# An adaLN transformer block with routed experts: expert rows carry the residual, results leave by plain scatters, last tiles overlap

## The chip, the cores and the metric

The kernel runs on one core of one Trainium2 chip. The metric is the device time of one execution in microseconds; the time before is the median of three runs.

## The reference

Sixteen batches of 512 tokens, 128 wide, go through attention with 16 heads and then through a feed-forward part in which each token has one of 32 experts beside a shared one. Both parts are modulated by six vectors per batch.

```
mod = (silu(c) @ wmod).reshape(16, 6, 1, 128)
sa, ca, ga, sb, cb, gb = (mod[:, k] for k in range(6))
ga, gb = (sign(g) * max(abs(g), 0.25) for g in (ga, gb))
h = layernorm(x) * (1 + ca) + sa
x = x + ga * attention(h)                    # 16 heads of 8, q and k rms-normed, softmax over 512 keys
h = layernorm(x) * (1 + cb) + sb             # 8192 tokens
logits = h @ gate_w                          # 32 experts
top, expert = max(logits), argmax(logits)
routed = down[expert](silu(gate[expert](h * sigmoid(top))) * up[expert](h * sigmoid(top)))
shared = shared_down(silu(shared_gate(h)) * shared_up(h))
out = x + gb * (shared + routed)             # all float32; inner width 256
```

## The kernel before

Each engine has a program of its own, and semaphores order them; nothing is scheduled by a tool, so the order of the code is the order on the engine. T is 4 (a batch is 4 tiles of 128 tokens), D 128, E 32, NB 16, N 512.

**The attention stage** is a loop over batches (`attend` in each engine's program). One batch has 32 slots (`PAIRS`); in each TensorE makes a pair of score tiles (L1220), ScalarE takes their exponential (L551) into `arena`, and TensorE multiplies them with the values (L1231, in every second slot). The slots also carry the rest: the projections of the batch after, and the "c" work of the batch before, which is its output projection, the residual `z`, the second layer norm, and then the following. `c_copy_hT` on ScalarE (L569) leaves the normed tokens transposed in `tT`; four logit matmuls (`c_logit`, L1265) stand in slots 17 and 18, one ahead of the values group of slot 17 and one behind it. `c_route` and `c_find_place` on VectorE (L850 to L872, with `c_count` of TensorE, L1270 to L1278) give each token a place in a table of rows in DRAM, `expert_rows`. Two experts share a region of it: one fills it upward, the other from the far end downward. `c_make_rows` and `c_scatter` on GpSimd (L470 to L490) write the token's row there: its input scaled by the sigmoid, the gate vector gb, and the token's number, 2 x 128 + 4 = 260 words. `c_ffn_step` and `c_downs` (TensorE, L1280 to L1300), `c_ffn_tanh` (ScalarE, L584) and `c_ffn_act` (VectorE, L878, L881) are the shared feed-forward, in four steps of two halves. `c_shared` (VectorE, L884 to L889) adds it to `z`, and SyncE's `store_z` (L368 to L373) writes `z` to `out`.

**The join.** The "c" work of the last batch has no attention beside it. The table of expert tiles is computed there too, on VectorE with three pairs of small matmuls (L1029 to L1071, L1365 to L1376): for each tile the first row, `t_row_i`, and the expert, `t_exp_i`, which engines load into registers (L398, L1396). Tiles have 128 rows, and the last tile of an expert reaches beyond its tokens, so 128 rows behind each expert's last token are written with a row of zeros whose token number lies out of bounds (`pad_regions`, L324 to L330). SyncE writes 16 of these, ScalarE and GpSimd 8 each, each with an address loaded into a register (L327).

**The expert stage.** 80 tiles in 10 rounds of R = 8. A tile is one load of 128 rows by SyncE (`load_tile`, L407 to L413) into `mx[r]`, and then, in a pipeline over several tiles: transpose (L1390), copy on ScalarE, gate and up matmul (`m_gate_up`, L1404, 512 wide), tanh on ScalarE (L633), two products on VectorE (`m_activate`, L1081, L1085), transposes (L1411), a copy on VectorE (`m_copy_hT`, L1091), the down matmuls (L1418), the product with gb on VectorE into one of four output buffers `m_y` (`m_scale`, L1098; the buffers are `o_tok`), and the scatter by GpSimd to the tokens' rows of `out` (`scatter_tile`, L515 to L521). That scatter adds to what lies there. The token numbers are copied out of the row by ScalarE (`m_copy_id`, L640). A scatter starts when its result is there, and `m_scale` of four tiles later waits until that scatter is done:

```
dve.wait_ge(m_out[r % RY], out_count(t))
v.tensor_tensor(m_y[r % RY], m_y_bank[r % 2][:, 0:D], mx[r][:, D:2 * D], ALU.mult)
```

Of the kernel before, what the change touches and what calls it, by code (L numbers as in the profile page):

```python
# [29 lines left out]
ALU = mybir.AluOpType  # L30
# [19 lines left out]
ROW = 2 * D + 4  # L50
ROW_ID = 2 * D
# [34 lines left out]
def layer(nc, x, Wq, Wk, Wv, Wo, qn_w, kn_w, gate_w, sg_w, su_w, sd_w, rg_w, ru_w, rd_w, c, wmod, out):  # L86
    ctx = ExitStack()
    with ctx:
# [3 lines left out]
        def sem(name):  # L92
# [30 lines left out]
        first_tile = sb("first_tile", [1, E])  # L123
# [3 lines left out]
        pad_rows = sb("pad_rows", [128, ROW])  # L127
# [44 lines left out]
        tmp_c = sb("tmp_c", [128, T, D])  # L172
        stats_c = sb("stats_c", [128, T, 6])
# [31 lines left out]
        t_exp = sb("t_exp", [1, TABLE])
# [3 lines left out]
        pad_at = sb("pad_at", [1, E])  # L209
        pad_at_i = sb("pad_at_i", [1, E], I32)  # L210
# [6 lines left out]
        mx = [stack_words[:, i * ROW:(i + 1) * ROW] for i in range(R - 1)] + [hT[:, 0:ROW]]  # L217
# [19 lines left out]
        wT_ps, wT_done, cmax_step, dummy_out = map(sem, ("wT_ps", "wT_done", "cmax_step", "dummy_out"))  # L237
# [15 lines left out]
        c_ffn_ps, c_tanh, c_ffn, c_down, c_z, c_sum = map(sem, ("c_ffn_ps", "c_tanh", "c_ffn", "c_down", "c_z", "c_sum"))  # L253

        t_ps, t_step, pad_out, pad_out_pool = map(sem, ("t_ps", "t_step", "pad_out", "pad_out_pool"))
        m_in = [sem(f"m_in{i}") for i in range(R)]
        m_out = [sem(f"m_out{i}") for i in range(RY)]
        z_out = sem("z_out")
        m_xT_ps, m_xT_sb, m_id_ready, m_gu, m_tanh, m_act, m_hT_ps, m_hT_sb, m_y_ps, m_y_sb = map(
            sem, ("m_xT_ps", "m_xT_sb", "m_id_ready", "m_gu", "m_tanh", "m_act", "m_hT_ps", "m_hT_sb", "m_y_ps", "m_y_sb"))  # L260
# [5 lines left out]
        CONSTANTS = 15  # L266
        W_LOADS = 16 * 6
        FFN_SLOTS = (18, 20, 22, 24)
        STACK_SLOTS = (26, 27, 28, 29)
        LOGIT_SLOTS = (17, 18)  # L270
        PROJECT_SLOTS = (2, 4, 6, 9)
        KEYS_SLOTS = (20, 22)

# [3 lines left out]
        PAD_SP, PAD_ACT, PAD_POOL = (0, 16), ((16, 20), (20, 24)), (24, E)  # L277
        AHEAD = 3
        PADS = 4
        PAD_STEP, TABLE_STEPS = 4, 23  # L280

        block = ctx.enter_context(nc.Block())

# [1184 lines left out]
```

## Time and profile before

| | |
|---|---|
| median of 3 runs | 987.08 us (986.96 to 987.7) |
| the profiled execution | 988.72 us, of which the span of the trace is 986.9 |
| TensorE matmuls busy | 865.6 us, 88% of the span |
| ScalarE busy | 663.0 us, 67% |
| VectorE busy | 657.2 us, 67% |
| GpSimd busy | 271.0 us, 27% |
| start: modulation, first batch's norm | 0 to 32 us |
| attention stage | 32 to 778 us |
| join | 778 to 822 us |
| expert stage | 822 to 987 us |

The busy shares are averages over stages that look very different, so they say little by themselves. The stages were cut at the places where the engines' work changes: the last exponential, the first transpose of the expert stage, the end of its first round.

### The profile page before, as it was taken

The page shows a single profiled execution, that of the slowest core. Times are in us where ns is not written, and L with a number is a line of the kernel's source. Part 1 is how long each engine was busy: PE and PEld are TensorE (multiplying, and loading weights), DVE is VectorE, ACT ScalarE, POOL GpSimd, SP SyncE. Part 2 cuts the span into 40 slices and gives each one's busy share as a digit, 9 for nine tenths or more (in the row PEclk, how much of TensorE's full clock was granted, in tenths as well). Part 3 has the DMA queues.
Part 4 walks back from the last instruction along what each step waited for, and adds up shares of the span by engine and source line. Part 5 has one row for each costly group of instructions (what it writes and reads, how often), then busy time and mean ns, then how long its engine had stood idle before and what let it go on. Part 6 is the DMA issues. An engine that isn't in the chain of part 4 may idle for free.

```text
span 986.9 us, 19692 instructions
## 1 busy us (share of the span) xinstructions
PE 865.6 (88%) x5894; PEld 391.7 (40%) x5895; DVE 657.2 (67%) x2196; ACT 663.0 (67%) x1044; POOL 271.0 (27%) x306
## 2 busy tenths in 40 slices
PE   3789999999999999999999999999999666999993
PEld 1223434343433333334334343434333243666662
DVE  8445868676776768585858686867655444777772
ACT  1487787878787878787878778787878402444440
POOL 1000202020202121221203020202021231888886
PEclk8589999999999999999999999999999957999996
DMA  3860011010101010101010000101010564566652
GB/s 112 267 206 7 23 29 39 12 46 5 50 1 50 1 50 2 50 6 45 17 34 23 29 23 28 40 11 45 2 45 1 178 194 117 102 105 103 102 99 30
DMA packets 58098, 57.43 MB, mean 58 GB/s; under 512 B 7632, under 2 KB 49632, under 8 KB 58000
## 3 DMA queue, kind: packets, MB, share of 16 engines
q1 hardware_dynamic: 41648, 40.78, 14.6%
q0 software_dynamic: 15024, 13.94, 7.6%
q10 hardware_dynamic: 1328, 1.47, 0.5%
q8 instruction: 53, 0.87, 0.4%
q14 instruction: 45, 0.37, 0.1%
HBM read 34.80 MB, written 22.40 MB: 58 GB/s over the span
## 4 chain that ended last, share of the span: by engine, by line
PE 60%; DVE 16%; issue 10%; ACT 9%; DMA 2%; SPq 2%; POOL 0%; DVEq 0%; ACTq 0%; POOLq 0%
PE pv L1231 16%; PE sc L1220 9%; PE sc L1404 7%; ACT arena L551 6%; PE ps_a L1165 5%; PE ps_c L1300 3%; PE ps_a L1181 3%; PE ps_c L1253 2%; DVE ffn_t L878 2%; PE pv L1411 2%; PE ps_a L1418 2%; PE ps_c L1418 1%; PE pv L1239 1%; PE ps_c L1265 1%; DVE ffn_h L881 1%
## 5 line engine op out<-in xcount | busy, mean ns | idle before, releaser
L551 ACT ACTIVATE arena<-sc 128x1024 f32<-128x1024 f32 x512 | 508.4, 1030 | 126.5 <-PE sc L1220 126.4
L1231 PE MATMUL pv<-arena,vx 128*16 128x512 f32 x2048 | 272.7, 604 | 0.8 <-ACT arena L551 0.8
L1220 PE MATMUL sc<-arena 32*128 32x512 f16 x1024 | 182.2, 388 | 21.5 <-ACT arena L551 15.9
L521 POOL DMA_INDIRECT out<-o_tok,m_id x80 | 123.6, 1544 | 48.0 <-DVE o_tok L1098 32.0
L1220 PEld LDWEIGHTS sc<-arena 32*128 32x128 f16 x1024 | 44.7, 91 | 224.5 <-issue 100.3
L465 POOL TENSOR_SCALAR rstd_c<-mv_c 128x4 f32<-128x4 f32 x16 | 4.9, 308 | 337.4 <-DVE mv_c L814 337.4
L1404 PE MATMUL sc<-wgu,qk_sq 128*128 x160 | 87.6, 630 | 0.0
L488 POOL DMA_INDIRECT expert_rows<-rows,place_i x64 | 65.3, 1021 | 46.3 <-DVE place_i L872 31.7
L633 ACT ACTIVATE qk<-sc 128x256 f32<-128x256 f32 x80 | 30.7, 384 | 53.5 <-PE sc L1404 33.8
L709 DVE TENSOR_TENSOR qk<-ps_a,wn_all 128x256 f32<-128x256 f32 x61 | 25.6, 420 | 57.7 <-ACT qk_sq L556 57.7
L1165 PE MATMUL ps_a<-wT,hT 128*128 128x384 f32 x122 | 57.1, 551 | 7.5 <-DVE hT L704 7.5
L762 DVE COPY arena<-ps_a 128x1024 f16<-128x1024 f16 x46 | 31.7, 689 | 44.8 <-PE ps_a L1181 44.8
L477 POOL TENSOR_SCALAR score<-score 128x4 f32<-128x4 f32 x16 | 3.1, 192 | 195.7 <-ACT score L580 195.7
L1292 PE MATMUL ps_a<-tT,sg_sb 128*128 128x256 f32 x128 | 46.5, 446 | 11.7 <-DVE ffn_h L881 11.7
L1231 PEld LDWEIGHTS pv<-arena,vx 128*16 128x16 f32 x2048 | 33.5, 94 | 57.6 <-issue 48.0
L1181 PE MATMUL ps_a<-ident_h,stack 128*128 128x128 f16 x368 | 29.2, 224 | 19.4 <-DVE stack L755 11.1
L1091 DVE COPY qk_sq<-pv 128x256 f32<-128x256 f32 x80 | 33.9, 424 | 17.4 <-PE pv L1411 15.2
L878 DVE SCALAR_TENSOR_TENSOR ffn_t<-ffn_t,ps_a 128x256 f32<-128x256 f32 x64 | 26.6, 416 | 24.1 <-ACT ffn_t L584 23.8
L584 ACT ACTIVATE ffn_t<-ps_a 128x256 f32<-128x256 f32 x64 | 24.6, 384 | 25.8 <-PE ps_a L1293 21.0
L789 DVE RECIPROCAL rec<-pv 128x16 f32<-128x16 f32 x64 | 16.0, 250 | 38.5 <-PE pv L1239 38.5
L556 ACT ACTIVATE qk_sq<-ps_a 128x256 f32<-128x256 f32 x61 | 23.7, 389 | 26.4 <-PE ps_a L1165 26.3
L1081 DVE SCALAR_TENSOR_TENSOR qk<-qk,sc 128x256 f32<-128x256 f32 x80 | 33.0, 412 | 12.8 <-ACT qk L633 10.2
(211 smaller groups left out, 1396.4 us busy)
## 6 DMA issues: line engine op xcount, KB each, us to landing
stack<-expert_rows SPq DMA_DIRECT2D x71, 130.0 KB, 2.1
mod_c<-mod_rows SPq DMA_DIRECT2D x16, 256.0 KB, 3.3
wgu<-in_L_ffn_routed_gate_w SPq DMA_DIRECT2D x1, 4096.0 KB, 16.9
wgu<-in_L_ffn_routed_up_w SPq DMA_DIRECT2D x1, 4096.0 KB, 28.3
out<-z SPq DMA_DIRECT2D x16, 256.0 KB, 3.7
expert_rows<-pad_rows SPq DMA_DIRECT2D x16, 130.0 KB, 4.0
mod_a<-mod_rows SPq DMA_DIRECT2D x15, 128.0 KB, 2.9
hT<-expert_rows SPq DMA_DIRECT2D x10, 130.0 KB
```

Of the source, the lines that this page charges most:

```text
L488: pl.indirect_dma_start(rows_dram, bass.IndirectOffsetOnAxis(place_i[:, t:t + 1].bitcast(U32), 0), rows[:, t, :], None, bounds_check=ALL_R ...
L521: pl.indirect_dma_start(out_rows, bass.IndirectOffsetOnAxis(m_id[r][:, :].bitcast(U32), 0), m_y[r % RY], None, bounds_check=TOKENS - 1, oo ...
L551: nc.scalar.activation(probs[s % NP], sc[s % 2][:, :], ACT.Exp, scale=c_reg).then_inc(exp_done, 1)
L878: v.scalar_tensor_tensor(ffn_t[:, j % 2, :], ffn_t[:, j % 2, :], 1.0, ps_a[:, 0:N // 2], ALU.add, ALU.mult)\
L1081: v.scalar_tensor_tensor(m_t[r % 2][:, :], m_t[r % 2][:, :], 1.0, sc[r % 2][:, 0:I], ALU.add, ALU.mult)\
L1091: v.tensor_copy(m_hT[r % 2][:, :], pv[1][:, 0:I]).then_inc(m_hT_sb, 1)
L1165: te.matmul(banks[t % len(banks)][:, 0:3 * D], hT[:, t * 128:(t + 1) * 128], wT[:, 0:3, :].rearrange("p w d -> p (w d)"), start=True, stop ...
L1181: last = te.transpose(ps[:, side, g, :], stack[:, side, t, g * HG:(g + 1) * HG, :] .rearrange("p h c -> p (h c)"), ident_h[:, :])
L1220: last = te.matmul(sc[s % 2][:, n * N:(n + 1) * N], qks[p][q, 1, g, t * 128:(t + 1) * 128], qks[p][q, 0, g, :], start=True, stop=True)
L1231: last = te.matmul(pv[g % 2][32 * j:32 * j + 16, :], vx[p][:, t, g * HG + j, :], probs[(2 * u + j // 2) % NP][:, j % 2 * N:(j % 2 + 1) * N ...
L1292: te.matmul(ps_a[:, 0:N // 2], sg_sb[:, k * 128:(k + 1) * 128], tokens, start=True, stop=True)
L1404: te.matmul(sc[r % 2][:, 0:2 * I], m_xT[r % 2][:, :], wgu[:, expert(r), :].rearrange("p o i -> p (o i)"), start=True, stop=True).then_inc( ...
```

## The change

Four things are changed together, and some code is only put in another form (slot numbers as named constants).

1. **The residual travels with the row.** A row of `expert_rows` has 3 x 128 + 4 = 388 words: input, gate vector, `z` with the shared part already added, number. `store_z` is gone. In the expert stage VectorE adds the row's `z` to its product (the new L1120, which waits for the product through `m_y_mul`), and the scatter to `out` no longer accumulates. A batch's row scatter waits for its `c_shared`, and follows `a_rstd_h` of the batch after next on GpSimd.
2. **The last tiles overlap.** An expert's last tile starts so that it ends at the last token, and rows that an earlier tile has done get 8192 added to their number (the table `skipped`, as ScalarE's bias), which puts them out of bounds. The 32 writes of zero rows in the join are gone. Only experts with fewer than 128 tokens read beyond theirs, so 128 rows at each end of each region are written once at the start, by two DMAs of 3.2 MB each on SyncE's queue and a small one. `pad_rows` now lies in `tmp_c`, and VectorE's first `c_residual` waits for these writes.
3. **The last shared feed-forward** has a PSUM bank for each of its four steps (`FFN_BANKS`), its products with `z` go tile by tile (`c_shared_last`), and each of the last four row scatters waits for its tile.
4. **Counts and logits.** `c_count` has five matmuls in place of 14. All four logits stand behind the values group of slot 17.

```diff
-ROW = 2 * D + 4
-ROW_ID = 2 * D
+ROW = 3 * D + 4
+ROW_GATE, ROW_Z, ROW_ID = D, 2 * D, 3 * D
...
+        pad_rows = tmp_c[:, :, :].rearrange("p t d -> p (t d)")[:, 0:ROW]
...
-        LOGIT_SLOTS = (17, 18)
+        LOGIT_SLOTS = (17, 17, 18, 18)
+        FFN_BANKS = (sc[0][:, 0:N], sc[0][:, N:], sc[1][:, 0:N], sc[1][:, N:])
...
+            sp.wait_ge(pool_const, CONSTANTS)
+            for at in (0, CAP - 128):
+                sp.dma_start(regions[at:at + 128, :, :], pad_rows.unsqueeze(1).to_broadcast([128, E // 2, ROW])).then_inc(pad_out, 16)
+            sp.dma_start(rows_dram[ALL_ROWS:, :], pad_rows).then_inc(pad_out, 16)
...
-                if not first:
-                    store_z(b.plus(-1))
...
-            sp.wait_ge(t_step, PAD_STEP)
-            pad_regions(sp, PAD_SP, pad_out)
             sp.wait_ge(t_step, TABLE_STEPS)
             first_rows = [tile_row(Step(r)) for r in range(AHEAD)]
-            sp.wait_ge(pad_out, 16 * PAD_POOL[0])
-            sp.wait_ge(pad_out_pool, 16 * (E - PAD_POOL[0]))
+            sp.wait_ge(pad_out, PADS_OUT)
...
             def c_scatter(b):
                 pool.wait_ge(c_place, b.at(4, 4))
                 pool.wait_ge(c_rows, b.at(3, 3))
+                if b.add < NB - 1:
+                    pool.wait_ge(c_z, b.at(2, 2))
                 alone(pool)
                 for t in range(T):
+                    if b.add == NB - 1:
+                        pool.wait_ge(z_last, t + 1)
+                        alone(pool)
...
                 pl.indirect_dma_start(out_rows, bass.IndirectOffsetOnAxis(m_id[r][:, :].bitcast(U32), 0),
-                                      m_y[r % RY], None, bounds_check=TOKENS - 1, oob_is_err=False, compute_op=ALU.add)\
+                                      m_y[r % RY], None, bounds_check=TOKENS - 1, oob_is_err=False)\
...
-                nc.scalar.copy(m_id[r][:, :], mx[r][:, ROW_ID:ROW_ID + 1].bitcast(I32)).then_inc(m_id_ready, 1)
+                nc.scalar.activation(m_id[r][:, :], mx[r][:, ROW_ID:ROW_ID + 1].bitcast(I32), ACT.Identity, bias=skipped[:, k])                    .then_inc(m_id_ready, 1)
...
             def c_residual(b):
+                if b.add == 0:
+                    dve.wait_ge(pad_out, PADS_OUT)
...
+            def c_shared_last(b, t):
+                dve.wait_ge(c_down, b.at(T, t + 1))
+                v.tensor_tensor(tmp_c[:, t, :], FFN_BANKS[t][:, 0:D], mod_c[:, 3, :], ALU.mult).then_inc(z_mul, 1)
+                dve.wait_ge(z_mul, t + 1)
+                v.tensor_tensor(rows[:, t, ROW_Z:ROW_Z + D], z[:, b.add * T + t, :], tmp_c[:, t, :], ALU.add).then_inc(z_last, 1)
...
             c_ffn_act(b, 0, FFN_BANKS)
+            c_ffn_act(b, 1, FFN_BANKS)
             c_find_place(b)
+            c_ffn_act(b, 2, FFN_BANKS)
+            c_ffn_act(b, 3, FFN_BANKS)
...
+                v.tensor_tensor(m_y[r % RY], m_y_bank[r % 2][:, 0:D], mx[r][:, ROW_GATE:ROW_GATE + D], ALU.mult)\
+                    .then_inc(m_y_mul, 1)
+                dve.wait_ge(m_y_mul, t.at(1, 1))
+                v.tensor_tensor(m_y[r % RY], m_y[r % RY], mx[r][:, ROW_Z:ROW_Z + D], ALU.add).then_inc(m_y_sb, 1)
...
             def m_downs(t, r):
                 pe.wait_ge(m_hT_sb, t.at(1, 1))
-                need(pe, m_y_sb, t.at(1, -1))
+                need(pe, m_y_mul, t.at(1, -1))
...
-            c_ffn_step(b, 0, None)
+            for j in range(FFN_STEPS - 1):
+                c_ffn_step(b, j, None, FFN_BANKS)
             c_count(b)
+            c_ffn_step(b, FFN_STEPS - 1, None, FFN_BANKS)
```

**The order on TensorE, slots 17 and 18 of an attention batch.** The values group is the row with `pv`, the logits are those with `gate_sb`, the scores those with `sc`. Before:

```order
L1259 MATMUL ps_c<-ident,h_c 128x128 x4
L1220 MATMUL sc<-arena 128x512 x4
L1265 MATMUL ps_c<-gate_sb,tT 128x32
L1231 MATMUL pv<-arena,vx 16x512 x4
L1265 MATMUL ps_c<-gate_sb,tT 128x32
L1220 MATMUL sc<-arena 128x512 x2
L1265 MATMUL ps_c<-gate_sb,tT 128x32 x2
L1292 MATMUL ps_a<-tT,sg_sb 128x256
L1293 MATMUL ps_a<-tT,su_sb 128x256
```

After, with the lines of the changed program:

```order
L1281 MATMUL ps_c<-ident,h_c 128x128 x4
L1242 MATMUL sc<-arena 128x512 x4
L1253 MATMUL pv<-arena,vx 16x512 x4
L1287 MATMUL ps_c<-gate_sb,tT 128x32 x2
L1242 MATMUL sc<-arena 128x512 x2
L1287 MATMUL ps_c<-gate_sb,tT 128x32 x2
L1317 MATMUL ps_a<-tT,sg_sb 128x256
L1318 MATMUL ps_a<-tT,su_sb 128x256
```

The first logit has moved behind the values group; nothing else has changed places.

**The order on TensorE in the join**, from the logits of the last batch on. The feed-forward steps are the pairs with `sg_sb` and `su_sb`, the count is the rows with `counts` and `onehot`. Before:

```order
L1265 MATMUL ps_c<-gate_sb,tT 128x32 x4
L1292 MATMUL ps_a<-tT,sg_sb 128x256
L1293 MATMUL ps_a<-tT,su_sb 128x256
L1275 MATMUL ps_c<-counts,ones_b 128x32
L1278 MATMUL ps_c<-onehot,before 128x32
L1275 MATMUL ps_c<-counts,ones_b 128x32
L1277 MATMUL ps_c<-onehot,ones_b 128x32
```

After:

```order
L1317 MATMUL sc<-tT,sg_sb 128x256
L1318 MATMUL sc<-tT,su_sb 128x256
L1317 MATMUL sc<-tT,sg_sb 128x256
L1318 MATMUL sc<-tT,su_sb 128x256
L1296 MATMUL ps_c<-counts,ones_b 128x128
L1298 MATMUL ps_c<-onehot,ones_b 128x96
L1298 MATMUL ps_c<-onehot,ones_b 128x64
L1298 MATMUL ps_c<-onehot,ones_b 128x32
L1300 MATMUL ps_c<-onehot,before 128x128
L1317 MATMUL sc<-tT,sg_sb 128x256
L1318 MATMUL sc<-tT,su_sb 128x256
```

Three steps of the feed-forward (the piece shows the last two) now stand ahead of the count, where one stood, and the fourth right behind it.

**The order on VectorE in a round of the expert stage**, one tile. `qk` holds the activations, `o_tok` the output buffers, `stack` the loaded rows. Before:

```order
L1080 REGISTER_ALU
L1081 SCALAR_TENSOR_TENSOR qk<-qk,sc 128x256
L1083 REGISTER_ALU
L1085 SCALAR_TENSOR_TENSOR qk<-qk,sc 128x256
L1091 COPY qk_sq<-pv 128x256
L1098 TENSOR_TENSOR o_tok<-ps_c,stack 128x128
```

After:

```order
L1099 REGISTER_ALU
L1100 SCALAR_TENSOR_TENSOR qk<-qk,sc 128x256
L1102 REGISTER_ALU
L1104 SCALAR_TENSOR_TENSOR qk<-qk,sc 128x256
L1110 COPY qk_sq<-pv 128x256
L1117 TENSOR_TENSOR o_tok<-ps_c,stack 128x128
L1120 TENSOR_TENSOR o_tok<-o_tok,stack 128x128
```

One more operation per tile, L1120, with both inputs in SBUF, behind the product that it needs.

## Rows read from the trace of the kernel before

**Rows 1.** Windows by stage: busy per engine, granted clock, DMA share, GB/s.

```profile
778.30:821.60 43.30, 18.92 (x85) 13.41 (x85) 19.30 (x76) 2.78 (x7) 11.72 (x18) 0.64 0.74 211
...
837.80:953.50 115.70, 112.01 (x577) 73.34 (x576) 90.45 (x257) 49.52 (x192) 96.41 (x64) 1.00 0.61 103
```

**Rows 2.** Source views of the two scatters: ns min/median/max, first and last start.

```profile
L521 POOL DMA_INDIRECT out<-o_tok,m_id x80: 1534/1542/1637, 833.1 to 979.3; - x80
...
L488 POOL DMA_INDIRECT expert_rows<-rows,place_i x64: 967/977/1280, 113.4 to 802.8; - x64
...
DMA to landing us min/median/max: 2.4/2.6/4.9
```

**Rows 3.** Chain that ended last, expert stage, first matmuls of tiles: start, us.

```profile
837.88 1.04 PE sc L1404 x2
...
852.23 1.03 PE sc L1404 x2
...
866.01 1.03 PE sc L1404 x2
...
966.35 1.02 PE sc L1404 x2
```

**Rows 4.** Timeline of VectorE, one tile: start, length, work, wait before it.

```profile
857.33 0.41 DVE L1081 SCALAR_TENSOR_TENSOR qk<-qk,sc 128x256 f32<-128x256 f32 x1
...
857.78 0.42 DVE L1085 SCALAR_TENSOR_TENSOR qk<-qk,sc 128x256 f32<-128x256 f32 x1
...
858.43 0.42 DVE L1091 COPY qk_sq<-pv 128x256 f32<-128x256 f32 x1 [0.23 <-PE pv L1411]
...
858.77 0.28 DVE L1098 TENSOR_TENSOR o_tok<-ps_c,hT 128x128 f32<-128x128 f32 x1
...
858.97 0.41 DVE L1081 SCALAR_TENSOR_TENSOR qk<-qk,sc 128x256 f32<-128x256 f32 x1
```

**Rows 5.** Source view of L862, then timelines of VectorE and GpSimd, one batch.

```profile
L862 DVE TENSOR_TENSOR place<-place,first_row x16: 277/880/965, 110.7 to 796.8; 128x128 f32<-128x128 f32 x16
...
488.69 1.70 DVE L755 TENSOR_TENSOR stack<-qk,stack 128x128 f16<-128x128 f32 x8
...
489.79 1.04 POOL L488 DMA_INDIRECT expert_rows<-rows,place_i  x1 [0.30 <-issue]
```

**Rows 6.** Timelines of TensorE and ScalarE around a batch's logits.

```profile
476.74 0.41 PE L1265 MATMUL ps_c<-gate_sb,tT 128*128 128x32 f32 x2 [0.35 <-ACT tT L569]
...
478.83 1.02 ACT L551 ACTIVATE arena<-sc 128x1024 f32<-128x1024 f32 x1 [0.30 <-PE sc L1220]
```

**Rows 7.** Chain from 795 to 822 us; its end; DMA issues of the page.

```profile
by line: SPq L330 31.2%; SPq L327 20.0%; issue 18.5%; DMA stack<-expert_rows 7.6%; SPq L398 4.9%; DVE top_f L850 3.7%; SPq L326 2.4%; PE pv L1390 1.8%; DVE ffn_h L881 1.6%; DVE ffn_t L878 1.3%; DVE place_f L869 1.1%; DVE onehot L852 1.1%; D
...
821.58 0.49 PE pv L1390
...
stack<-expert_rows SPq DMA_DIRECT2D x71, 130.0 KB, 2.1
```

**Rows 8.** Timelines of TensorE, VectorE and GpSimd in the join.

```profile
792.34 1.20 PE L1292 MATMUL ps_a<-tT,sg_sb 128*128 128x256 f32 x2
...
795.68 0.21 PE L1275 MATMUL ps_c<-counts,ones_b 128*128 128x32 bf16 x1 [1.29 <-DVE onehot L852]
...
797.77 0.17 DVE L872 CAST place_i<-place_f 128x4 int32<-128x4 f32 x1
...
798.82 1.11 POOL L488 DMA_INDIRECT expert_rows<-rows,place_i  x1 [3.55 <-DVE place_i L872]
...
810.98 3.55 PE L1300 MATMUL ps_c<-sd_sb,ffn_h 128*128 128x128 f32 x16 [3.11 <-DVE ffn_h L881]
```

**Rows 9.** Timeline of TensorE, the last tile's down matmuls.

```profile
972.08 1.22 PE L1418 MATMUL ps_c<-arena,qk_sq 128*128 x4 [0.20 <-DVE o_tok L1098]
```

**Rows 10.** Timelines of SyncE and VectorE at the start.

```profile
36.78 0.43 SPq L380 DMA_DIRECT2D wgu<-in_L_ffn_routed_gate_w  x1
...
76.00 1.13 DVE L689 SCALAR_TENSOR_TENSOR h_a<-z,mv_a,mod_a 128x128 f32<-128x128 f32 x4
```

More of the change, by code:

```diff
@@ L322, in later_rounds @@
                 eng.end_ifs()
-        def pad_regions(eng, experts, done):
-            with eng.Fori(experts[0] // PADS, experts[1] // PADS) as i:
-                _, ats = nc.values_load_multi_w_load_instructions(pad_at_i[0:1, bass.ds(i * PADS, PADS)], engines=(eng.engine,),
-                                                                  min_val=0, max_val=ALL_ROWS)
-                for at in ats:
-                    eng.dma_start(rows_dram[bass.ds(at, 128), :], pad_rows[:, :]).then_inc(done, 16)
         def batches(attend):
@@ L501, in attend @@
                     c_make_rows(prev)
-                    c_scatter(prev)
                 if later > 1:
                     a_rstd_h(b.plus(2))
+                if not first:
+                    c_scatter(prev)
             batches(attend)
@@ L997, in attend @@
                 if first:
+                    table_constants()
                     dve.wait_ge(x_rest, 16)
@@ L1074, in _ @@
-            for j in range(2, FFN_STEPS):
-                c_ffn_act(b, j)
-            c_shared(b)
+            v.tensor_copy(e_end[:, :], pv[0][0:E, 0:1]).then_inc(t_step, 1)
+            v.tensor_tensor(e_start[:, :], pv[0][0:E, 0:1], e_tiles[:, :], ALU.subtract).then_inc(t_step, 1)
+            v.tensor_scalar(t_last_round[:, :], pv[0][0:1, 128:129], -1.0, None, ALU.add).then_inc(t_step, 1)
+            dve.wait_ge(t_step, 6)
+            v.tensor_scalar(at_row[:, :], tile_iota[:, :], e_start[:, :], 128.0, ALU.subtract, ALU.mult).then_inc(t_step, 1)
@@ new lines, in _ @@
+            v.tensor_scalar(t_last_round[:, :], t_last_round[:, :], R.bit_length() - 1, None, ALU.arith_shift_right)\
+                .then_inc(t_step, 1)
+            dve.wait_ge(t_step, 11)
+            v.scalar_tensor_tensor(at_row[:, :], own_dir[:, :], tile_base[:, :], own[:, :], ALU.add, ALU.mult).then_inc(t_step, 1)
+            dve.wait_ge(t_step, 13)
+            dve.wait_ge(t_skip, 1)
+            v.tensor_tensor(repeated[:, :], repeated[:, :], own[:, :], ALU.mult).then_inc(t_skip, 1)
@@ new lines, in _ @@
+            v.tensor_scalar(own_dir[:, :], own[:, :], tile_dir[:, :], None, ALU.mult).then_inc(t_skip, 1)
+            dve.wait_ge(t_ps, 3)
+            v.tensor_scalar(t_row_i[:, :], pv[1][0:1, 0:TABLE], float(ALL_ROWS), None, ALU.add).then_inc(t_step, 1)
+            v.tensor_copy(t_exp_i[:, :], pv[1][0:1, 128:128 + TABLE]).then_inc(t_step, 2)
+            dve.wait_ge(t_skip_ps, 1)
+            v.tensor_scalar(skipped[:, :], ps_c[:, 0:TABLE], lane[:, :], 127.0 / 2, ALU.mult, ALU.add).then_inc(t_skip, 1)
@@ L1316, in attend @@
                     scores(b, p, s)
-                    if not first and s in LOGIT_SLOTS:
-                        c_logit(prev, 2 * LOGIT_SLOTS.index(s))
                     if s % 2 and s > 1:
@@ L1415, in m_downs @@
                 pe.wait_ge(m_hT_sb, t.at(1, 1))
-                need(pe, m_y_sb, t.at(1, -1))
+                need(pe, m_y_mul, t.at(1, -1))
+                if t.reg is None and t.add == 1:
+                    pe.wait_ge(t_skip, 6)
                 for k in range(IK):
```

288 lines of the change are left out of this document (146 added, 142 removed).

## Prediction

> **What bounds the kernel now.** I read the kernel by its stages first [rows 1], then the engine that is fullest in each stage, then the chain of waits at each join. The attention stage, 32 to 778 us, is a dense weave of TensorE, ScalarE and VectorE. Then come three stretches that the change touches more.
>
> The join, 778.3 to 821.6 us: TensorE is busy 18.92 of 43.3 us, at a mean granted clock of 0.64 of 2.4 GHz, so for most of it at the lower level, 1.2 GHz [rows 1]. By the chain of waits, the part from 795 us on is SyncE's: 31.2% of it are the zero-row writes it issues, 20.0% the register loads for their addresses, and TensorE's first transpose of the expert stage begins at 821.58 [rows 7]. Shared feed-forward, scatter and table are all done long before that.
>
> The expert stage: in the nine rounds from 837.8 on TensorE is busy 112.01 of 115.70 us, which looks like the bound, but GpSimd has 96.41 us in 64 scatters [rows 1]. All 80 accumulating scatters take 1.542 us each, and start on average (979.3 - 833.1) / 79 = 1.851 us apart [rows 2]: 0.31 us of gap. TensorE from the second round's first matmul to the last tile's: (966.35 - 837.88) / 71 = 1.81 us a tile [rows 3]. In an early round, when the scatters had not yet piled up, 8 tiles took 866.01 - 852.23 = 13.78 us, 1.72 a tile [rows 3]. So GpSimd sets the pace, through the waits for a free output buffer, and TensorE lies 0.1 us a tile below it.
>
> **Term 1, the attention stage.** Two of four logit matmuls stood ahead of a values group, where TensorE waits 0.35 us for the copied tT; after that ScalarE waits 0.30 us for the next scores [rows 6]. The values group needs only exponentials that precede the copy on ScalarE; put first, it fills the wait. ScalarE's exponential can then start up to 0.30 us earlier, and the feed-forward's tanh queued behind it too, which VectorE is waiting for. 15 batches x 0.30 = 4.5 us. Bounds: nothing, if a later wait of the batch takes it back; 15 x 0.35 = 5.3. I take 4.5, since VectorE and TensorE hand the work to each other without a pause for the rest of that stretch. Five count matmuls in place of 14 have the same 448 columns and stand where TensorE next waits for VectorE: nothing, up to 0.2 us a batch. The row scatter now follows the shared output, about 10 us later in a batch, and the wait for it stands behind the rstd work that others need: nothing queues behind it until the next batch's c_rstd_h. The z store's disappearance frees a queue that nobody waited for.
>
> **Term 2, the join.** Gone: 32 zero-row writes with their address loads. New on the path: the last scatters carry z, so they follow the feed-forward. On the clock of before: the feed-forward's first matmul starts at 792.34, and a step of two such gate and up parts takes 2.0 us at the lower level of the clock (1.20 for one [rows 8], overlapped a little). The count stands behind three steps, so at 798.4, or about 797 if the clock rises meanwhile; it started at 795.68 and its place was ready at 797.77 + 0.17, 2.26 us after [rows 8]: now 799.3 to 800.7. Two activation pairs of VectorE follow, 4 x 0.42 [rows 4], 801.0 to 802.4. The down matmuls took 3.55 us for sixteen [rows 8], a quarter is 0.9, or half that at full clock; the first tile's multiply and add (0.32 + 0.20 by the pitches in [rows 4]): z of the first tile at 802.0 to 803.8, middle 802.9, and the others within the scatters' own pitch. The first scatter starts 0.88 us after what releases it (797.94 to 798.82 [rows 8]); three more at 0.977 + 0.31 = 1.29 [rows 2]; landing 2.6, at most 4.9 [rows 2] (I take 3.0); 0.2 for SyncE; the tile's load 2.1 [rows 7], I take 2.4 for 388 words in place of 260. Sum: 802.9 + 0.9 + 3.9 + 3.0 + 0.2 + 2.4 = 813.3, against 821.58: **8.3 us**. Bounds: 802.0 with 2.6 and 2.1 is 811.7, a gain of 9.9; 803.8 with 4.9 and 2.6 is 816.3, 5.3. The table (some twenty small steps of VectorE, two matmul pairs, three register loads of SyncE) ends within the scatters' 7 us; without that cover it would cost about 2.
>
> **Term 3, the rounds.** A plain scatter should cost what the row scatter costs, the only plain one here: 0.977 against 1.542 [rows 2]. The pitch is then 1.29, under TensorE's. Bounds: 0.97 and, if the accumulate is not what makes it dear, 1.54. The next in line is VectorE, which gains an add per tile. Its pitches now [rows 4]: 0.45 from the first activation op to the second (dependent: 0.41 + 0.04), then a wait until 858.43, 0.34 from copy to scale, 0.20 from scale to the next tile. Without the wait the second activation takes the copy's 0.34. With the add, dependent on the scale, 0.28 + 0.04 = 0.32 more: 0.45 + 0.34 + 0.34 + 0.32 + 0.20 = 1.65 us. TensorE's own pitch within a round is 1.64 (VectorE follows it tile by tile there, and 0.45 + 0.65 + 0.34 + 0.20 = 1.64). So both become nearly equal, and the 0.23 us of VectorE's idle time are what pays for the add. With the 0.7 us by which the early round exceeds eight tiles (13.78 - 8 x 1.64), I take 13.9 a round (8 x 1.65 + 0.7), eight rounds and seven tiles at 1.65: 111.2 + 11.6 = 122.8, against 128.47: 5.7. Tile loads of 1552 B a row come later by the add and land later; there are about 1.5 us of slack, with a stall at the first round's turn; I give 0.5 back: **5.2 us**. Bounds: 13.6 a round (VectorE and TensorE in step) 8.1; rounds at 14.8, a loss of about 1.6. Two more edits go with this one. The token ids take a bias on ScalarE, which is busy 49.52 of 115.70 us [rows 1]: nothing. The down matmuls' wait for a free bank is for the scale as before, not for the add: nothing.
>
> **Term 4, the end.** The last tile's down matmuls end at 972.08 + 1.22 [rows 9]. Scale and add, 0.6, then the scatters left over: with a pitch of 1.29 against four results within 3 us, one and a half of them: the last starts at about 975.7, against 979.3 [rows 2]: **3.6 us**. Bounds 2.5 and 5.
>
> **Term 5, the start.** 6.4 MB of padding rows go through the queue ahead of the second batch's modulation rows and the expert weights, which were issued at 36.78; their first reader behind it is at 76.00 [rows 10]. At the join's mean of 211 GB/s [rows 1] they take 30 us: 67, and with a landing of 3 us 70. Hidden, with 6 us to spare. VectorE's first residual waits for the padding too, since it lies in tmp_c, and comes after that reader. One more constant on GpSimd: 0.2 us lost.
>
> Sum: 4.5 + 8.3 + 5.2 + 3.6 - 0.2 = 21.4. The profiled execution took 988.72 us: 967.3. It lies 1.64 above the median of the runs, 987.08, so for the median **965.7 us**.
>
> **A rule that speaks against it.** VectorE's two-SBUF-input op is where the rows and a rule must be weighed. VectorE's add of place and first_row, both in SBUF, took between 277 and 965 ns, with a median of 880; the eight subtractions of L755, also of two SBUF inputs, took 1.70 us, 0.21 each, while a batch's row scatters were running [rows 5]. So such an op can be held up for 0.6 us, but not by scatters, and I count the add at its 0.32. The Trainium skill, "SBUF — State Buffer", section "Who interferes with whom", says that a VectorE op with two SBUF inputs and a GpSimd instruction that reads SBUF exclude each other, and that the second fully waits. A scatter reads its indices from SBUF; by that rule the new add would wait for it, and the sum would be that of rival C. The rows of L755 don't agree with it for a scatter.
>
> **The rivals.**
> A, the accumulate is not the price, 1.54 stays. For it: the two scatters differ in their row size and their tables too. Against: each has 128 rows and a bounds check, and the dearer one has the shorter rows. GpSimd then works 1.851 x 80 from its first scatter as before, and the end moves by terms 1, 2 and 5 alone: 12.6, 974.5 us. Chance 0.07.
> B, VectorE becomes the bound clearly: branch, registers and waits make its round 14.5. Then term 3 is about 0: 971 us. For it: sums of pitches leave no air. Chance 0.15.
> C, slower: the add is held up by the scatter beside it as the add of place is, by 880 - 277 = 0.6 us. VectorE's tile is then 1.65 + 0.6 = 2.25; 72 tiles lose 0.44 each against 1.81, 32 us, the first round and the end some 4: 971 + 36 = 1007 us. It decides from 2.03 us a tile on, where the 16.2 us of terms 1, 2, 4 and 5 are used up over 72 tiles (1.81 + 0.22). Against: L755. Chance 0.05, of which 0.01 where the two cancel.
> D, the padding is slow (150 GB/s, 43 us): it ends at 80, and with the landing VectorE's centering of 76 is 6 us late, and the transposes behind it too: 972. For it: these are writes to 16 regions far apart. Against: the join's mean was held back by SyncE's issuing, so the queue can do more. Chance 0.08.
> E, the attention stage gives its 0.30 back in each batch, at the next scores: 970. Chance 0.14.
> The forecast has 0.51, its own range 962 to 968.
>
> The range goes down to the better bounds of terms 1 to 4 (0.8 + 1.6 + 2.9 + 1.4 = 6.7 below: 959, and I take 958) and up to 975, which takes in A, B, D and E; C and sums of two of them lie outside. About 2 us, 0.2%, is what a measurement can tell from no change. From the cases: slower 0.04 and same 0.01 (both C), faster 0.95.
>
> **What would show it.** The first transpose of the expert stage near 809 (813 less term 1), with the zero-row issues gone from the chain; scatters of 1.0 us there, GpSimd with idle time waiting for VectorE; rounds of 13.9 with VectorE's wait for the transposes gone; the 0.35 us wait of the logits gone and the batch 0.3 shorter. It is wrong if the scatters still take 1.54, if the add takes more than 0.3, or if the batches keep their length.

## The result and the profile after

The changed kernel takes 971.82 us (median of 4 runs, 970.63 to 974.37) against 987.39 for the kernel before on the same chip: a ratio of 0.9843, 95% interval 0.9821 to 0.9866. That is 15.6 us faster. The forecast was 965.7 in a range of 958.0 to 975.0, so the time lies inside the range, 6 us above the forecast. The profiled execution took 970.63 us, with a span of 968.9; it is the fastest of the four, and the profiled one of before, 988.72, was above its median. A second trace of the changed kernel (in the table: "again", the experiment e7 below) shows which differences belong to the change.

| from the traces, us | before | changed | changed, again | forecast of the difference |
|---|---|---|---|---|
| start to the first batch's transposes of normed tokens | 100.31 | 96.22 | 100.22 | +0.2 |
| a batch of the attention stage (mean of the first 13) | 46.89 | 46.36 | 46.36 | -0.30 (-4.5 in all) |
| last batch's transposes to the expert stage's first | 32.76 | 25.06 | 24.69 | -8.3 |
| first gate and up matmul to the second round's | 15.05 | 14.61 | 14.49 | |
| a round, mean of the eight that follow | 14.47 | 14.77 | 14.70 | about -0.6 (-5.2 with the last seven tiles) |
| the last round's first tile to its last | 12.71 | 13.78 | 13.68 | |
| last tile's gate and up matmul to the last scatter's start | 13.04 | 10.37 | 10.28 | -3.6 |
| last scatter's start to the span's end | 7.65 | 9.04 | 9.04 | 0 |

So the attention stage gave more than forecast and the join nearly what was forecast, while the rounds, from which 5 us were expected, became slower, and the stretch behind the last scatter grew. First the windows of the changed kernel that answer to [rows 1]: the join from its transposes on, and eight rounds.

```profile
776.70:801.75 25.05, 15.16 (x63) 12.24 (x63) 12.90 (x59) 2.22 (x6) 5.43 (x7) 0.64 0.34 104
...
817.50:935.70 118.20, 116.44 (x578) 74.54 (x577) 104.92 (x320) 53.59 (x192) 62.82 (x64) 1.00 0.51 136
```

GpSimd fell from 96.41 to 62.82 us in 64 tiles, as it should, and VectorE rose from 90.45 to 104.92: with TensorE it is now the fullest engine. The source view of the new add, and the page's group of the scatter (answering to [rows 2]):

```profile
L1120 DVE TENSOR_TENSOR o_tok<-o_tok,stack x50: 291/292/294, 811.8 to 954.8; 128x128 f32<-128x128 f32 x50
```

```profile
L516 POOL DMA_INDIRECT out<-o_tok,m_id x80 | 78.7, 984 | 85.3 <-DVE o_tok L1120 57.5
```

A scatter takes 0.984 us in place of 1.542, and GpSimd now idles 85.3 us, 57.5 of them waiting for VectorE's add. VectorE's timeline of a tile and the start of the next, answering to [rows 4]:

```profile
871.51 0.41 DVE L1100 SCALAR_TENSOR_TENSOR qk<-qk,sc 128x256 f32<-128x256 f32 x1
871.96 0.42 DVE L1104 SCALAR_TENSOR_TENSOR qk<-qk,sc 128x256 f32<-128x256 f32 x1
872.30 0.42 DVE L1110 COPY qk_sq<-pv 128x256 f32<-128x256 f32 x1
872.63 0.28 DVE L1117 TENSOR_TENSOR o_tok<-ps_c,stack 128x128 f32<-128x128 f32 x1
872.95 0.29 DVE L1120 TENSOR_TENSOR o_tok<-o_tok,stack 128x128 f32<-128x128 f32 x1
873.16 0.41 DVE L1100 SCALAR_TENSOR_TENSOR qk<-qk,sc 128x256 f32<-128x256 f32 x1
873.61 0.42 DVE L1104 SCALAR_TENSOR_TENSOR qk<-qk,sc 128x256 f32<-128x256 f32 x1
874.24 0.42 DVE L1110 COPY qk_sq<-pv 128x256 f32<-128x256 f32 x1 [0.21 <-issue]
```

From one tile's first activation to the next one's it is 873.16 - 871.51 = 1.65 us with no gap. The tile after it already waits 0.21 ahead of its copy and takes 1.94 (the next first activation is at 875.10). Of the nine tiles from 867.89 to 884.55 us two took 1.64 or 1.65, the pitch of the forecast, and the others 1.70 to 2.32.

The logits, answering to [rows 6]: TensorE's timeline of a batch of the changed kernel.

```profile
467.74 0.40 PE L1242 MATMUL sc<-arena 32*128 32x512 f16 x4
468.07 1.05 PE L1253 MATMUL pv<-arena,vx 128*16 128x512 f32 x8
469.05 0.63 PE L1287 MATMUL ps_c<-gate_sb,tT 128*128 128x32 f32 x4
469.62 0.39 PE L1242 MATMUL sc<-arena 32*128 32x512 f16 x2
```

The wait is gone, and two logits stand together. The chain that ends the join, answering to [rows 7], no longer has a zero-row write:

```profile
796.09 0.25 DVE t_row_i L1087
796.34 0.18 DVE t_exp_i L1088
796.52 0.02 issue
796.54 0.48 SPq L397
...
799.15 2.55 DMA stack<-expert_rows
801.70 0.04 issue
801.75 0.49 PE pv L1416
```

It runs over the table (L1087), SyncE's three register loads of tile addresses (L397, 796.54 to 798.9) and the first tile's load of 2.55 us. The last row scatter started at 795.92, landed 2.6 us later, at 798.5, and lies beside that.

### The profile page after: what moved, and what is told of

Its sections match the earlier page's. It is cut to its first block, busy times and chain, and to the rows that moved or that the text cites. A ratio compares the mean times of both kernels' runs of the same rounds, so it can differ in the third digit from the quotient of the medians.

```text
span 968.9 us, 19321 instructions
## 1 busy us (share of the span) xinstructions
PE 858.3 (89%) x5753; PEld 387.9 (40%) x5754; DVE 676.3 (70%) x2287; ACT 666.2 (69%) x1044; POOL 220.9 (23%) x297
## 3 DMA queue, kind: packets, MB, share of 16 engines
q1 hardware_dynamic: 35168, 46.32, 17.3%
## 4 chain that ended last, share of the span: by engine, by line
PE 59%; DVE 17%; ACT 12%; issue 9%; DMA 1%; SPq 1%; POOL 0%; DVEq 0%; ACTq 0%; POOLq 0%
PE pv L1253 15%; ACT arena L545 10%; PE sc L1242 9%; PE sc L1430 8%; PE ps_a L1187 5%; PE ps_c L1326 3%; PE ps_a L1203 3%; PE ps_c L1275 2%; DVE ffn_t L878 2%; PE pv L1437 2%; PE ps_a L1446 2%; PE ps_c L1446 2%; PE pv L1261 1%; DVE ffn_h L881 1%; PE pv L1416 1%
## 5 line engine op out<-in xcount | busy, mean ns | idle before, releaser
L516 POOL DMA_INDIRECT out<-o_tok,m_id x80 | 78.7, 984 | 85.3 <-DVE o_tok L1120 57.5
L1317 PE MATMUL ps_a<-tT,sg_sb 128*128 128x256 f32 x120 | 41.6, 428 | 11.0 <-DVE ffn_h L881 9.6
L622 ACT COPY qk_sq<-pv 128x128 f32<-128x128 f32 x81 | 21.5, 266 | 34.6 <-PE pv L1416 28.8
L1261 PE MATMUL pv<-ident,oT 128*128 128x128 f32 x256 | 39.6, 277 | 2.1 <-ACT oT L569 0.7
L453 POOL TENSOR_SCALAR rstd_a<-mv_a 128x4 f32<-128x4 f32 x16 | 3.8, 239 | 164.8 <-DVE mv_a L672 164.8
```

The costliest lines, as they stand in the source:

```text
L516: pl.indirect_dma_start(out_rows, bass.IndirectOffsetOnAxis(m_id[r][:, :].bitcast(U32), 0), m_y[r % RY], None, bounds_check=TOKENS - 1, oo ...
L1261: last = te.transpose(pv[g % 2][:, t * 128:(t + 1) * 128], oT[g % 2][:, t * 128:(t + 1) * 128], ident[:, :])
L1317: te.matmul(ps[:, 0:N // 2], sg_sb[:, k * 128:(k + 1) * 128], tokens, start=True, stop=True)
```

## The experiments

Each was timed beside the kernel before, and a ratio is against that. One execution of either kernel can be some 4 us longer or shorter than another by its start (e7), so where a ratio leaves room, the stage in the trace decides.

**e1: no add.** The scattered rows are the products.

```diff
-                    .then_inc(m_y_mul, 1)
-                dve.wait_ge(m_y_mul, t.at(1, 1))
-                v.tensor_tensor(m_y[r % RY], m_y[r % RY], mx[r][:, ROW_Z:ROW_Z + D], ALU.add).then_inc(m_y_sb, 1)
+                    .then_inc(m_y_sb, 1)
...
-                need(pe, m_y_mul, t.at(1, -1))
+                need(pe, m_y_sb, t.at(1, -1))
```

> The changed kernel without VectorE's add of z per tile; the scattered rows hold the product alone, so the residual is missing from the output. Theory V (VectorE, filled by the new add, sets the pace of the rounds): its tile falls from about 1.65 us plus waits to 1.33, TensorE is next at 1.64, the eight rounds that took 14.77 us each fall to about 13.8, and with the end the kernel is 8 to 9 us faster than the changed one, some 963. Rival W (the wider tile loads, or TensorE itself, set the pace): rounds stay within 0.2 us of 14.77 and the time within 2 us of the changed kernel's.

966.19 us, 4 to 6 less than the changed kernel, ratio 0.9795 (0.9772 to 0.9818). Rounds of 14.00 us in place of 14.77 and 14.70; the last seven tiles 13.04 in place of 13.78 and 13.68. Theory V holds, in some two thirds of its size: 4 to 6 us where 8 to 9 were expected, rounds of 14.0 and not 13.8. The window of eight rounds, and VectorE's wait at the place where the add had been:

```profile
817.60:929.60 112.00, 110.07 (x578) 72.73 (x577) 88.47 (x257) 53.58 (x192) 62.87 (x64) 1.00 0.54 144
```

```profile
868.64 0.42 DVE L1104 SCALAR_TENSOR_TENSOR qk<-qk,sc 128x256 f32<-128x256 f32 x1
869.30 0.42 DVE L1110 COPY qk_sq<-pv 128x256 f32<-128x256 f32 x1 [0.23 <-PE pv L1435]
869.64 0.28 DVE L1117 TENSOR_TENSOR o_tok<-ps_c,stack 128x128 f32<-128x128 f32 x1
```

VectorE waits for TensorE's transposes in each tile again, which was the slack that the forecast spent on the add.

**e2: the logits in their old places.**

```diff
                     scores(b, p, s)
+                    if not first and s in (17, 18):
+                        c_logit(prev, 2 * (s - 17))
...
-                        for t in range(T):
-                            if s == LOGIT_SLOTS[t]:
-                                c_logit(prev, t)
+                        if s in (17, 18):
+                            c_logit(prev, 2 * (s - 17) + 1)
```

> The changed kernel with the logits in their old places: one ahead of the values group in slots 17 and 18, one behind. Theory P (TensorE is the attention stage's pace, so its whole stall comes back): a batch goes from 46.35 to 46.88 us, 8 us slower than the changed kernel. Rival S (only ScalarE's 0.30 us a batch counts, as in the prediction): 46.65 a batch, 4.5 us. Rival C (the gain came from the counts or the missing z store): nothing.

978.5 us, ratio 0.992 (0.990 to 0.9941): some 7 us slower than the changed kernel. A batch takes 46.90 us, that of before within 0.01. Theory P holds, S and C fall. TensorE around the logits:

```profile
473.25 0.40 PE L1242 MATMUL sc<-arena 32*128 32x512 f16 x4
474.00 0.41 PE L1287 MATMUL ps_c<-gate_sb,tT 128*128 128x32 f32 x2 [0.35 <-ACT tT L563]
474.34 1.05 PE L1253 MATMUL pv<-arena,vx 128*16 128x512 f32 x8
475.32 0.41 PE L1287 MATMUL ps_c<-gate_sb,tT 128*128 128x32 f32 x2
475.66 0.39 PE L1242 MATMUL sc<-arena 32*128 32x512 f16 x2
```

From the scores of slot 17 to those of slot 18 it is 2.41 us here and 469.62 - 467.74 = 1.88 in the changed kernel: 0.53. Of that, the scores' 0.33 to the next start leave 0.42 of waiting at the first logit; the other 0.11 is what two logits apart cost (0.34 to the next start, each) over two together (0.57).

**e3: the kernel before, with a plain scatter.** The residual, which `store_z` puts into the output, is then overwritten.

```diff
-                                      m_y[r % RY], None, bounds_check=TOKENS - 1, oob_is_err=False, compute_op=ALU.add)\
+                                      m_y[r % RY], None, bounds_check=TOKENS - 1, oob_is_err=False)\
```

> The kernel before with one word changed: the scatter to the output does not accumulate, so the residual is missing from the output. Theory G (GpSimd's 1.54 us per accumulating scatter set the pace of the rounds before): a scatter takes 0.98, a round falls from 14.5 to about 13.8 us, the results left over at the end go faster, and the kernel is 8 to 9 us faster, some 979. Rival T (TensorE set the pace, and the scatters only lay beside it): 2 to 3 us from the end alone, rounds as before.

980.68 us, ratio 0.9947 (0.9928 to 0.9966). A scatter takes 0.972 us, a round 13.92 in place of 14.47. Theory G holds for the rounds; the time fell by 5.8 us, less than its 8 to 9. The last scatter starts 8.97 us after the last tile's gate and up matmul, in place of 13.04. But from there to the end it is 9.71 us, in place of 7.65; no theory had that.

```profile
L521 POOL DMA_INDIRECT out<-o_tok,m_id x80: 967/972/1013, 830.9 to 968.5; - x80
```

```profile
835.60:947.00 111.40, 109.47 (x578) 72.47 (x577) 88.51 (x257) 46.70 (x192) 62.23 (x64) 1.00 0.38 108
```

With rows of 260 words this is 13.92 a round; e1, with 388 and no add either, has 14.00. So the wider loads cost at most some 0.1 us a round.

**e4: the copy of the transposed activations on ScalarE.**

```diff
-                v.tensor_copy(m_hT[r % 2][:, :], pv[1][:, 0:I]).then_inc(m_hT_sb, 1)
...
+            def tile(t, r, first=False):
                 m_copy_xT(t.plus(1), (r + 1) % R)
                 m_gate_tanh(t, r)
+                if not (first and r < 2):
+                    m_copy_hT(t.plus(-2), (r - 2) % R)
                 m_copy_id(t, r)
```

(`m_copy_hT` is now ScalarE's, with `nc.scalar.copy` and the same two waits; VectorE's own is gone.)

> The changed kernel with the copy of the transposed activations (0.42 us a tile) moved from VectorE to ScalarE, behind the tanh of a tile. Theory V: VectorE's tile falls to 1.31, ScalarE's rises to some 1.3, TensorE is next at 1.64: rounds of 13.8 to 14.0, 6 to 8 us faster than the changed kernel, some 964. Rival L (the chain of dependent steps over two tiles, not VectorE's fill, sets the pace): within 2 us of the changed kernel, or slower since the copy now waits behind the tanh.

961.65 us, ratio 0.9751 (0.9728 to 0.9773): 8.5 to 10 us faster than the changed kernel. Rounds of 13.79 us, the last seven tiles 12.21. Theory V holds. The window and VectorE's timeline:

```profile
821.80:932.10 110.30, 108.31 (x578) 72.05 (x577) 85.53 (x257) 65.01 (x256) 62.49 (x65) 1.00 0.55 146
```

```profile
869.36 0.29 DVE L1125 TENSOR_TENSOR o_tok<-o_tok,vx 128x128 f32<-128x128 f32 x1
869.88 0.42 DVE L1110 SCALAR_TENSOR_TENSOR qk<-qk,sc 128x256 f32<-128x256 f32 x1 [0.23 <-ACT qk L627]
...
871.52 0.42 DVE L1110 SCALAR_TENSOR_TENSOR qk<-qk,sc 128x256 f32<-128x256 f32 x1 [0.23 <-ACT qk L627]
```

A tile takes 871.52 - 869.88 = 1.64 us, the pitch that the prediction had read for TensorE, and VectorE waits 0.23 in each.

**e5: the last feed-forward in one bank.**

```diff
-            for j in range(FFN_STEPS - 1):
-                c_ffn_step(b, j, None, FFN_BANKS)
-            c_count(b)
-            c_ffn_step(b, FFN_STEPS - 1, None, FFN_BANKS)
+            c_ffn_step(b, 0, None)
+            c_count(b)
+            for j in range(1, FFN_STEPS):
+                c_ffn_step(b, j, None)
...
+            pe.wait_ge(exp_done, NB * PAIRS)
```

(VectorE's and ScalarE's parts likewise.)

> The changed kernel with the last shared feed-forward in one PSUM bank and its steps in the order of before (one ahead of the count, three behind it). Theory Z (with the zero-row writes gone, the way over z and the last scatters is the path of the join): the steps wait for each other again, the down matmuls start some 4 us later, and so do the scatters and the first transpose of the expert stage: 25.1 us from the normed transposes to it become 29, the time 4 us more. Rival Y (SyncE's zero-row writes were the whole join, and the feed-forward is covered by the table and the register loads): within 1 us.

977.73 us, ratio 0.990 (0.9883 to 0.9916). From the normed transposes to the expert stage's first it is 30.01 us in place of 25.06 and 24.69. Theory Z holds, 1 us larger than expected. (The time is 7.6 us above that of e7, measured together. Beside the join, the first round of the expert stage takes 15.19 us and the second 16.41 here, where the changed kernel has 14.61 and 14.49, and then 15.37 and 15.10.) The down matmuls of the changed kernel, then those of e5:

```profile
789.25 3.62 PE L1326 MATMUL sc<-sd_sb,ffn_h 128*128 128x128 f32 x16 [1.39 <-DVE ffn_h L881]
```

```profile
778.66 1.12 PE L1280 MATMUL ps_c<-ident,h_c 128*128 128x128 f32 x4 [6.09 <-DVE h_c L829]
...
789.07 1.22 PE L1316 MATMUL ps_a<-tT,sg_sb 128*128 128x256 f32 x2 [1.38 <-DVE ffn_h L881]
...
795.98 3.78 PE L1325 MATMUL sc<-sd_sb,ffn_h 128*128 128x128 f32 x16 [1.26 <-DVE ffn_h L881]
```

They start 17.3 us after the transposes here, 12.6 in the changed kernel. Of the join's 7.7 us, then, 2.75 (32.76 to 30.01) are left if the banks are taken away, and the banks with their order are worth 5, once the zero-row writes are gone. No run has the banks with the zero-row writes.

**e6: 14 count matmuls.** The loop of before in `c_count`.

```diff
-                te.matmul(o, ones_b[:, :], counts[:, :].unsqueeze(1).to_broadcast([128, T, E]), start=True, stop=False)
...
+                for t in range(T):
+                    o = ps_c[:, t * E:(t + 1) * E]
+                    te.matmul(o, ones_b[:, :], counts[:, :], start=True, stop=False)
+                    for u in range(t):
+                        te.matmul(o, ones_b[:, :], onehot[:, u, :], start=False, stop=False)
+                    last = te.matmul(o, before[:, :], onehot[:, t, :], start=False, stop=True)
```

> The changed kernel with the 14 count matmuls of before in place of five. Theory N (the next feed-forward step waits for VectorE anyway, so 0.24 us per batch is only waited elsewhere): a batch stays at 46.36 us, the time is unchanged. Rival M (TensorE is the pace, and these are 14 instructions on it): 0.24 a batch, 3.6 us slower.

972.61 us, ratio 0.9843 (0.9821 to 0.9866), beside 0.9827 (0.9808 to 0.9846) for the changed kernel (e7), measured together. A batch takes 46.361 us, as in the changed kernel. Theory N holds for the batch: there the counts are worth nothing. The medians lie 2.4 us apart, which is less than what the start can move.

**e7: the changed kernel again**, with no edit.

> The changed kernel once more, unaltered, for a second trace. Theory A (the 4 us by which the traces differ at 100 us are the chance of the clock at the start): batches of 46.36 and rounds of 14.6 to 14.8 us again, but the first batch's normed transposes anywhere from 96 to 100 us. Rival B (the change itself makes the start faster): 96 to 96.5 again.

970.18 us, ratio 0.9827 (0.9808 to 0.9846). Theory A holds: 100.22 us to the first normed transposes, as in the trace of before, where the first trace of the changed kernel had 96.22. The windows of the first and of this trace:

```profile
32.00:50.00 18.00, 14.21 (x76) 3.69 (x72) 6.21 (x24) 11.68 (x15) 1.36 (x2) 0.81 1.06 351
```

```profile
32.00:50.00 18.00, 14.42 (x62) 3.46 (x62) 5.83 (x23) 9.93 (x12) 1.36 (x2) 0.61 1.06 352
50.00:104.00 54.00, 49.15 (x339) 15.91 (x336) 32.08 (x107) 45.75 (x58) 3.19 (x5) 0.94 0.63 180
```

The mean granted clock from 32 to 50 us was 0.81 of full speed (2.4 GHz) in the one and 0.61 in the other, which was below full speed once more behind 50 us (0.94). The scores show when it rose from its lower level (1.2 GHz) to full speed: a pair takes 0.60 or 0.61 us ahead of that and 0.39 behind it, from 41.64 on in the first trace and from 46.20 on in this one. The trace of before is like this one: 0.61 at 43.92, 0.39 at 46.26.

```profile
41.64 0.39 PE L1242 MATMUL sc<-arena 32*128 32x512 f16 x2
```

```profile
43.91 0.60 PE L1242 MATMUL sc<-arena 32*128 32x512 f16 x2
...
46.20 0.39 PE L1242 MATMUL sc<-arena 32*128 32x512 f16 x2
```

The same program does either, and the work ahead of the rise is the same; the twelve traces of the two kernels and their variants reach the first normed transposes between 95.3 and 100.3 us.

**e8: e4 with one register load ahead.** 

```diff
-        AHEAD = 3
+        AHEAD = 1
```

> The kernel with the copy on ScalarE, and with it only one of three register loads of tile addresses ahead of the wait for the last row scatter. Theory T (the path of the join ends in the table and SyncE's register loads, and the scatters land a little earlier): the first transpose comes 0.5 to 1.0 us earlier, 24.2 us after the normed transposes in place of 25.0. Rival Q (the last scatter's landing sets it): no change at the first tile, and the next two tiles up to 0.8 us later.

960.84 us, ratio 0.9736 (0.9715 to 0.9757), not to be told from e4's by the times. In the trace both theories have a share. The first transpose comes 23.54 us after the normed ones, in place of 24.95 in e4, which is T and more; but the chain now goes over a scatter's landing, and the second tile's load lands at 803.65:

```profile
796.47 3.30 DMA expert_rows<-rows,place_i
799.76 0.02 issue
...
801.18 2.47 DMA stack<-expert_rows
803.65 0.04 issue
803.70 0.47 PE pv L1418
```

The second round starts 39.98 us after the normed transposes, in place of 40.67: 0.7 us are left, little more than the 0.5 by which the two traces of the changed kernel differ there (40.83 and 40.34). With three loads ahead the register loads end last, 0.4 us behind the scatters' landing; with one the scatters do.

**e9: the kernel before, with the copy on ScalarE.** The edit of e4 on the kernel before.

> The kernel before with the copy of the transposed activations moved from VectorE to ScalarE, as in the fastest version. Theory G (accumulating scatters at 1.85 us a tile are the pace of the kernel before, so that only the plain scatter lets a lighter VectorE count): rounds stay at 14.3 to 14.9 us, the time within 2 us of the kernel before. Rival V (VectorE was the pace before too): rounds of 13.8, 6 us faster.

984.33 us, ratio 0.9983 (0.997 to 0.9997). Rounds of 14.31 us on average: 13.8 to 14.1 at first, and 14.7 to 14.8 from the sixth round on, when the scatters, still 1.542 us each, have fallen behind. Theory G holds. VectorE had not been the pace before; the lighter VectorE pays only beside the plain scatter.

**e10: accumulating scatters, with the add.** 

```diff
-                                      m_y[r % RY], None, bounds_check=TOKENS - 1, oob_is_err=False)\
+                                      m_y[r % RY], None, bounds_check=TOKENS - 1, oob_is_err=False, compute_op=ALU.add)\
```

> The changed kernel with the scatters to the output accumulating again, with VectorE's add of the residual kept; the output then holds what lay there as well. Theory D (VectorE's 14.7 us a round and GpSimd's 1.85 x 8 = 14.8 are both limits, and each fills the other's gaps little): rounds of 14.8 to 15.2, up to 4 us slower there, and the 1.4 us between the last scatter's start and the end that the plain scatters had added are given back. Rival E (VectorE alone is the limit): rounds of 14.7, and 1 us faster than the changed kernel by the end. If the longer end does not come from the plain scatter, it stays at 9.05 us here.

973.03 us, ratio 0.9863 (0.9846 to 0.988). A scatter takes 1.555 us. Rounds of 15.01 us, and 7.31 us from the last scatter's start to the end, where the plain one has 9.04. Theory D holds: VectorE and GpSimd are both limits at nearly the same height, and the longer end belongs to the plain scatter.

## Why the prediction held and where it did not

**What bounded the kernel.** Right for the rounds: GpSimd's accumulating scatters set their pace before (e3, e9), and TensorE was next. (The 115.70 us of [rows 1] are eight rounds, not nine; nothing is worked out from that.) That SyncE's zero-row writes ended the join rests on the chain [rows 7], from which they are gone after the change; no run puts them back alone.

**Term 1, the attention stage: wrong in size.** 4.5 us were forecast, from the first batch's transposes to the last's it was 688.51 us before, 680.47 and 681.39 after, a gain of 7.1 to 8.0. The step that failed is "ScalarE's exponential can then start up to 0.30 us earlier": the gain was taken from ScalarE's wait, while TensorE's whole wait came off, 0.42 us at its starts, and 0.11 more since the logits stand together (e2). The upper bound of 15 x 0.35 left this second part out. That the counts bring nothing was right (e6), and for the reason given, since TensorE waits next: from its first count to the feed-forward step it takes 0.80 us with five matmuls and 0.81 with 14.

**Term 2, the join: right in the sum.** 8.3 us forecast, 7.7 to 8.1 measured. The path over z was costed well. The step that the table "ends within the scatters' 7 us" was off: the chain ends with the table and SyncE's register loads, level with the scatters' landing (e8). What the forecast did not say is how much the four banks carry: without them 2.75 us would have been left (e5).

**Term 3, the rounds: wrong.** 5.2 us forecast as a gain; from the second round's first tile to the last tile it was 128.46 us before, 131.95 and 131.30 after: a loss of 2.8 to 3.5. The scatter's price, the add's (0.29 us and a gap) and the tile of 1.65 on VectorE were all met. The step that failed is "I take 13.9 a round (8 x 1.65 + 0.7)". It lets VectorE at 1.65 and TensorE at 1.64 run side by side at their own pitches. The measured rounds are 14.7. With 0.32 us of slack on VectorE the round is 14.0 (e1), and with the copy off it 13.8 (e4), so it is slack on VectorE that was missing. That a short wait of one engine becomes a wait of the other where neither has slack is argued and not shown. Nor is the loss a matter of chance: from first activation to first activation, averaged over eight rounds, VectorE's tiles take 1.70, 1.65, 1.93, 1.70, 1.68, 1.91, 2.38 and 1.82 us in the first trace, and within 0.08 of that in the second. Tiles three and six lose 0.3 in nearly every round, and the turn of the loop (the step from one round's tiles to the next, at the last two) loses 0.9 where 0.7 was taken; what singles out those two tiles is open. The nearest rival is B, with its 14.5 a little low: it had VectorE's branch, registers and waits in the round, but VectorE's work fills only 104.92 of the 118.20 us. The chance of 0.15 was too small for two engines whose pitches came out 0.01 apart.

**The rule on two SBUF inputs.** The new add took 291 to 294 ns in all 80 tiles, so rival C did not come. The Trainium skill, "SBUF — State Buffer", section "Who interferes with whom", lets a VectorE op with two SBUF inputs contend with a GpSimd instruction that reads SBUF. Where a scatter is counted as one, as in the prediction, the trace does not agree: the add at 872.95 (0.29 us) lies inside the scatter of 872.44 to 873.42, and L755 had shown the same [rows 5]. The same section of the Trainium skill infers that a `tensor_tensor` takes only the read side of the shared ports, while making a DMA's descriptors needs the write side; with that the trace agrees. The add of place that was held up before (0.61 us at 486.04) stood beside a multiplication of GpSimd, from 485.46 to 486.50, and not beside a scatter.

**Term 4, the end: wrong in size.** 3.6 us forecast, 1.3 to 1.4 measured. The scatters left over were fewer, as expected, and gave 2.7: 10.3 us from the last tile to the last scatter, against 13.04. The step that failed is one that the term does not have: it counts up to the last scatter's start and puts what follows at nothing. The end after a plain scatter is 1.39 us longer, and by e3 and e10 that is the plain scatter's. What fills it is the drain instruction on GpSimd's queue at the end of the program. Before, then changed:

```profile
L88 POOLq DRAIN  x1: 4609/4609/4609, 982.1 to 982.1; - x1
```

```profile
L88 POOLq DRAIN  x1: 6612/6612/6612, 962.0 to 962.0; - x1
```

It takes 2.0 us more, and the plain scatter's own completion comes 0.6 sooner. In e3 the drain takes 7.26 us, in e10 4.28. Why it is longer behind plain scatters is open.

**Term 5, the start: right.** The padding is hidden. VectorE's first residual is released by TensorE, not by the padding:

```profile
88.14 0.69 DVE L802 TENSOR_TENSOR tmp_c<-ps_c,mod_c 128x512 f32<-128x512 f32 x1 [1.43 <-PE ps_c L1275]
```

The DMA engines moved 351 GB/s from 32 to 50 us (the windows of e7), where 211 had been assumed. Rival D did not come. The 4 us by which the first two traces differ there are the clock's.

**The sum.** 21.4 us were forecast. The spans differ by 18.1 us (first trace, 4.1 of it the clock's at the start) and 14.4 (second trace), the medians by 15.6. With a like start, then, some 14 us were gained, two thirds of the forecast. The time lies inside the range because the range reached up to rival B's time and beyond, and by some luck, as errors balance in part: the rounds gave 8 to 9 us less than forecast and the end 2, the attention stage 2.6 to 3.5 more. The likeliest case's own range, 962 to 968, does not hold it; the mechanism that came is nearest to rival B's.

## What to carry to other kernels

When work is moved off the bounding engine onto one that would then stand level with the next bound, do not count on the common pitch: here two engines at 1.64 and 1.65 us a tile ran at 1.84 (with the turn of the loop), and 0.3 us of slack on one gave 0.1 of it back. Look for a third engine with room; ScalarE's was 45% full, and the copy moved there turned the rounds' loss of 3 us into a gain of 6 (128.46 to 122.51 us from the second round to the last tile, e4). A stall on the engine that sets a stage's pace is worth the whole of it, not what the engine behind it waits.

## What was not expected of the hardware

A plain indirect scatter occupies GpSimd for 0.97 to 0.98 us, an accumulating one for 1.54 to 1.56; but from the last one's start to the end of the program it is 9.03 to 9.71 us with the plain one and 7.31 to 7.65 with the accumulating one, in every trace, since the drain on GpSimd's queue takes 6.61 to 7.26 us in place of 4.28 to 4.61. The clock's rise at the start of the attention stage comes at 41.6 us in one execution and 46.2 in another of the same program, and the first normed transposes come 4 us later with it (96.22 and 100.22).
